# Attention scores of head pairs over 64 rows or over all 128, in a conditioned transformer block

**Trace summary.** One profiled execution on the slowest core, in us unless ns is written; L12 is line 12 of the kernel. 1 busy time (PEld: TensorE's weight loads), 2 busy tenths in 40 slices (PEclk: granted clock), 3 DMA queues, 4 the chain that ended last, 5 costly groups with the idle time before them and its releaser, 6 DMA issues.

```text
span 112.9 us, 2094 instructions; the slowest of 8 cores (110.9 to 112.9 us)
## 1 busy us (share of the span) xinstructions
PE 102.7 (91%) x749; PEld 81.9 (73%) x749; DVE 83.4 (74%) x205; ACT 58.4 (52%) x120; POOL 45.3 (40%) x68
## 2 busy tenths in 40 slices
PE   1709999979999999999999999999979999999990
PEld 1607999765899656678646666575759899999990
DVE  2793687997986887667888897979992696559711
ACT  4331580190462596375795675757696790325200
POOL 6700443741631084382991075199470055400000
DMA  3788899840000000000000000000000000020011
GB/s 82 209 223 280 197 276 304 294 176 9 0 0 0 0 0 0 3 6 0 3 0 0 6 0 0 0 6 0 0 3 0 6 0 0 0 93 6 0 46 46
DMA packets 4816, 6.42 MB, mean 57 GB/s; under 512 B 961, under 2 KB 3396, under 8 KB 4806
## 3 DMA queue, kind: packets, MB, share of 16 engines
q1 hardware_dynamic: 4768, 6.27, 18.5%
q0 software_dynamic: 32, 0.01, 0.1%
q10 hardware_dynamic: 6, 0.00, 0.0%
HBM read 5.76 MB, written 0.52 MB: 56 GB/s over the span
## 4 chain that ended last, share of the span: by engine, by line
PE 74%; DMA 9%; DVE 6%; issue 3%; SPq 2%; POOL 2%; ACT 1%; POOLq 0%; DVEq 0%
PE s L952 30%; PE mb L952 22%; PE po L952 10%; DMA prob<-in_wqkv 9%; PE mb L1080 4%; PE mb L1032 4%; PE s L1032 3%; DVE h_lo L721 1%; DVE aff L860 1%; POOL wqkv_lo L402 1%; DVE xh L714 1%; DVE h_hi L718 1%; POOL rstd L317 1%; PE mb L970 1%; ACT wqkv_hi L479 1%
## 5 line engine op out<-in xcount | busy, mean ns | idle before, releaser
L780 DVE TENSOR_REDUCE tok_q<-s 128x2 fp32r<-128x512 f32 x32 | 21.2, 685 | 4.1 <-PE s L952 3.9
L512 ACT ACTIVATE prob<-s 128x512 f32<-128x512 f32 x32 | 17.5, 597 | 6.7 <-PE s L952 6.4
L952 PE MATMUL s<-stk 64*128 64x256 f32 x128 | 18.8, 316 | 0.2 <-DVE tok_q L780 0.2
L952 PEld LDWEIGHTS s<-stk 64*128 64x128 f32 x128 | 12.6, 185 | 7.9 <-issue 5.0
L952 PE MATMUL mb<-w_hi,stk 128*128 128x256 f32 x64 | 12.0, 282 | 0.0
L952 PEld LDWEIGHTS mb<-w_hi,stk 128*128 128x128 f32 x64 | 10.0, 189 | 0.0
L583 ACT ACTIVATE prob<-s,vec 128x256 f32<-128x256 f32 x16 | 7.1, 470 | 5.3 <-PE s L952 5.3
L952 PE MATMUL po<-prob,val 128*32 128x256 f32 x128 | 9.8, 390 | 0.0
L952 PE MATMUL mb<-w_lo,stk 128*128 128x256 f32 x32 | 9.0, 281 | 0.0
L952 PE MATMUL s<-h_hi,w_hi 128*128 128x256 f32 x32 | 8.4, 282 | 0.0
L952 PE MATMUL s<-h_hi,w_lo 128*128 128x256 f32 x32 | 8.4, 283 | 0.0
(11 more groups left out here) (186 smaller groups left out, 248.1 us busy)
## 6 DMA issues: line engine op xcount, KB each, us to landing
ada_both<-in_ada SPq DMA_DIRECT2D x2, 512.0 KB, 9.1
w_raw<-in_w SPq DMA_DIRECT2D x1, 1024.0 KB, 12.4
wp_both<-in_w SPq DMA_DIRECT2D x1, 1024.0 KB, 5.6
prob<-in_wqkv SPq DMA_DIRECT2D x1, 768.0 KB, 9.9
wp_both<-in_wproj_t SPq DMA_DIRECT2D x1, 512.0 KB, 3.8
X<-in_x SPq DMA_DIRECT2D x2, 256.0 KB, 8.4
rows<-in_rows_late SPq DMA_DIRECT2D x1, 384.0 KB, 8.4
prob<-in_wo SPq DMA_DIRECT2D x1, 256.0 KB, 7.9
```

The lines of the kernel that those rows point to most:

```text
L512: nc.scalar.activation(prob[:, G % 2, h], score_bank(G, h), ACT.Exp, scale=1.0 / float(np.sqrt(HD))).then_inc(exped, 1)
L780: v.tensor_reduce(tok_q[:, b, :, head, ROW_MAX:ROW_MAX + 1], s1[:, h % 2], AX.X, ALU.max, negate=True).then_inc(maxed, 1)
L952: return nc.tensor.matmul(o, lhs, rhs, start=start, stop=stop, skip_group_check=True)
```

**Starting point.**

| what | value |
|---|---|
| time, median of 3 runs | 113.89 us (113.7 to 115.27) |
| profiled execution: its own time, span of the slowest core | 114.74 us, 112.9 us |
| granted TensorE clock, all cores | 1.0 |
| TensorE busy | 102.7 us, 91% |
| VectorE, ScalarE, GpSimd busy | 83.4 us, 58.4 us, 45.3 us |
| share of TensorE in the chain that ended last | 74% |

**Reference program.**

```python
h = _ada_norm(x, cond, ln1_g, ln1_b, ada1_w, ada1_b)       # x: (16, 256, 256)
q, k, v = (_split_heads(h @ w + b) for w, b in ...)         # 16 heads x 16
q = _apply_rotary(q, sin, cos); k = _apply_rotary(k, sin, cos)
scores = jnp.einsum('bhqd,bhkd->bhqk', q, k) / np.sqrt(HD)
scores = jnp.where(attn_mask[:, None, None, :], scores, -jnp.inf)
attn = jax.nn.softmax(scores, axis=-1)
out = jnp.einsum('bhqk,bhkd->bhqd', attn, v)
x = x + out.reshape(...) @ wo + bo
h = _ada_norm(x, cond, ln2_g, ln2_b, ada2_w, ada2_b)
return x + jax.nn.gelu(h @ ff_w1 + ff_b1) @ ff_w2 + ff_b2
```

**Patch.** The keys of a pair of heads are laid apart: for each head j a key tile holds its 64 rows and zeros in the other 64, zeroed once by GpSimd. A score is then one product over 128 rows, query stack by padded keys. A key stack is copied in two halves, so it takes two copies instead of one. The second sequence's query stacks are copied by VectorE and its key stacks, both halves, by ScalarE; the first sequence's first two key stacks have one half on each. The roundings of the first feed-forward weight move on ScalarE from the first sequence's stacks to the groups 1 to 4. Nine fillers around the stacks and four in the modulation go.

```diff
-WARM = {..., "modulation": 2, "stacks": 5, ...}
+WARM = {..., "modulation": 1, "stacks": 2, ...}
...
-        stk = sb("stk", [P, 2, PAIRS, TOK], F32R)
+        stk_q = sb("stk_q", [P, PAIRS, TOK], F32R)
+        apart = sb("apart", [P, 2, 2, KD, 2, SEQ], F32R)
+        apart_late = [h_parts[:, :, :, 0:SEQ], wq[:].rearrange("p k (i n) -> p k i n", i=2)]
...
-        STK_BY = [["act", "dve"] * 2 + ["act"] * 4, ["act", "dve", "dve", "act"] * 2]
+        STK_BY = [[("act",), ("dve", "act")] * 2 + [("act",), ("act", "act")] * 2, [("dve",), ("act", "act")] * 4]
...
+        def keys_apart(b, h, j):
+            return apart_late[j] if b and h == 0 else apart[:, 0 if b else h, j]
...
+        def stack_parts(b, u, engine):
+            h, t, a = UNITS[u]
+            if a == 0:
+                return [(stk_q[:, 4 * h:4 * h + 4, tile(b, t)],
+                         STK_BANK[b][u].rearrange("p (i n) -> p i n", i=4))] * (STK_BY[b][u] == (engine,))
+            src = STK_BANK[b][u].rearrange("p (k i n) -> p k i n", k=KD, i=2)
+            return [(keys_apart(b, h, j)[SLOT * j:SLOT * (j + 1), :, :, t * P:(t + 1) * P], src[SLOT * j:SLOT * (j + 1)])
+                    for j in range(2) if STK_BY[b][u][j] == engine]
...
+            for j in range(2):
+                gp.memset(apart[:, j].bitcast(F32), 0.0).then_inc(apart_zeroed, 1)
...
+            pool.wait_ge(emb_done, 2 * NB)
+            pool.wait_ge(v_done, 1)
+            for j in range(2):
+                gp.memset(apart_late[j].bitcast(F32), 0.0).then_inc(apart_zeroed, 1)
...
-            for i in range(W_QUARTERS):
-                upper_weight("1", i)
             stack(0, range(6, 8))
             for G in range(GROUPS):
...
                 stack(1, stacks[early:])
+                if 1 <= G <= W_QUARTERS:
+                    upper_weight("1", G - 1)
...
-                    a = mm(s1[:, j, t], stk[r, 0, p, tile(b, t)], stk[r, 1, p, seq(b)])
+                    a = mm(s1[:, j, t], stk_q[:, p, tile(b, t)], keys)
...
-                    a = mm(score_bank(G, h)[:, t], stk[r, 1, p, tile(b, t)], stk[r, 0, p, seq(b)])
+                    a = mm(score_bank(G, h)[:, t], keys[:, t * P:(t + 1) * P], stk_q[:, p, seq(b)])
```

More of the change, by code:

```diff
@@ L70 @@
 R_RMS, R_BV, R_BO, R_F2, R_N = 0, D, 2 * D, 3 * D, 4 * D
-WARM = {"mean": 10, "turn": 6, "affine": 3, "modulation": 2, "stacks": 5, "turn2": 6, "hidden": 5}
+WARM = {"mean": 10, "turn": 6, "affine": 3, "modulation": 1, "stacks": 2, "turn2": 6, "hidden": 5}
 def build(nc, x_in, cond, cond_t, mask, wproj_t, rows_early, rows_late, vecs, bias_row, rope, ident_in,
@@ L124, in build @@
         xh = sb("xh", [P, TT, D])
-        h_hi, h_lo = sb("h_hi", [P, KD, TOK], F32R), sb("h_lo", [P, KD, TOK], F32R)
+        h_parts = sb("h_parts", [P, 2, KD, TOK], F32R)
+        h_hi, h_lo = h_parts[:, 0], h_parts[:, 1]
         rot = sb("rot", [P, NT, 2, 2 * D])
@@ L138, in build @@
         on_hi, on_lo = sb("on_hi", [P, NP, SEQ], F32R), sb("on_lo", [P, NP, SEQ], F32R)
-        g_hi, g_lo = stk[:, 0], stk[:, 1]
+        g_hi, g_lo = stk_q, apart[:].rearrange("p h j k i n -> p (h j k i n)").rearrange("p (m n) -> p m n", m=MF)
         g = prob[:].rearrange("p u t j n -> p (u t j n)").rearrange("p (m n) -> p m n", m=MF)
@@ L185, in build @@
         tok_q_ready, tok_k_ready = sem("tok_q_ready"), [sem("tok_k_ready0"), sem("tok_k_ready1")]
-        slots_ready = sem("slots_ready")
+        slots_ready, apart_zeroed = sem("slots_ready"), sem("apart_zeroed")
         v_done, v_ready = sem("v_done"), sem("v_ready")
@@ L243, in tile @@
             return slice(b * SEQ + t * P, b * SEQ + (t + 1) * P)
+        def keys_apart(b, h, j):
+            return apart_late[j] if b and h == 0 else apart[:, 0 if b else h, j]
         def wait_stacked(eng, b, units):
             for e in ("act", "dve"):
-                n = (STK_BY[0] if b else []).count(e) + STK_BY[b][:units].count(e)
+                n = sum(by.count(e) for by in (STK_BY[0] if b else []) + STK_BY[b][:units])
                 if n:
                     eng.wait_ge(stk_ready[e], n)
+        def stack_parts(b, u, engine):
[6 more added lines that the diff above has]
+                    for j in range(2) if STK_BY[b][u][j] == engine]
         block = ctx.enter_context(nc.Block())
@@ L494, in stack @@
                 for u in units:
-                    if STK_BY[b][u] == "act":
-                        h, t, a = UNITS[u]
+                    for dst, src in stack_parts(b, u, "act"):
                         act.wait_ge(tq_done, 8 * b + u + 1)
-                        nc.scalar.copy(stk[:, a, 4 * h:4 * h + 4, tile(b, t)],
-                                       STK_BANK[b][u].rearrange("p (i n) -> p i n", i=4)).then_inc(stk_ready["act"], 1)
+                        if u % 2:
+                            act.wait_ge(apart_zeroed, 2 * (b + 1))
+                        nc.scalar.copy(dst, src).then_inc(stk_ready["act"], 1)
             def exp(G, h):
@@ L516, in put_maxima @@
                 act.wait_ge(mt_done, G + 1)
-                nc.scalar.copy(stk[:, 0, 2 * gr:2 * gr + 2, seq(b)],
+                nc.scalar.copy(stk_q[:, 2 * gr:2 * gr + 2, seq(b)],
                                flat(mb[0]).rearrange("p (i n) -> p i n", i=2)).then_inc(max_added, 1)
@@ L768, in stack @@
                 for u in units:
-                    if STK_BY[b][u] == "dve":
-                        h, t, a = UNITS[u]
+                    for dst, src in stack_parts(b, u, "dve"):
                         dve.wait_ge(tq_done, 8 * b + u + 1)
-                        v.tensor_copy(stk[:, a, 4 * h:4 * h + 4, tile(b, t)],
-                                      STK_BANK[b][u].rearrange("p (i n) -> p i n", i=4)).then_inc(stk_ready["dve"], 1)
+                        if u % 2:
+                            dve.wait_ge(apart_zeroed, 2 * (b + 1))
+                        v.tensor_copy(dst, src).then_inc(stk_ready["dve"], 1)
             def maxima(G, h):
@@ L1021, in stack @@
                     if b == 0:
-                        q, n = ((h_whole[1], 1), (rotated, 1), (rotated, 2), (h_whole[0], 1), (stk_ready["dve"], 1),
-                                (stk_ready["act"], 2), (stk_ready["act"], 3), (stk_ready["act"], 4))[u]
-                        pe.wait_ge(q, n)
+                        if u < 4:
+                            pe.wait_ge(*((h_whole[1], 1), (rotated, 1), (rotated, 2), (h_whole[0], 1))[u])
+                        else:
+                            wait_stacked(pe, 0, (2, 3, 5, 6)[u - 4])
                     elif u < 2:
@@ L1038, in scores_for_max @@
                 p, j = 2 * gr + h // 2, h % 2
-                r = slice(SLOT * j, SLOT * (j + 1))
+                keys = keys_apart(b, gr // 2, j)[:, p % 4 // 2, p % 2]
                 if h == 0 and gr % 2 == 0:
                     wait_stacked(pe, b, 4 * (gr // 2 + 1))
+                    pe.wait_ge(apart_zeroed, 2 * (b + 1))
                 if HG * G + h >= 2:
```

**Outcome.** Run time went up by 2.5%.

The kernel after takes 116.94 us (median of 4, 116.57 to 117.1) against 113.81 us before: ratio 1.0252, 95% interval 1.0209 to 1.0294, so slower.

What follows compares the result with a forecast made beforehand. The prediction took TensorE to set the time from 36.8 to 81 us. Whole-row products saving 2.5 us and fillers 1.5 sum to 4.0, less 0.8 given back: 110.6 us, range 109.0 to 112.5.

Steps and rivals of the forecast that it cites:

- Whole-row products save TensorE 2.5 us, net of the lost overlap: Score products on TensorE's chain, 36.8 to 81 us: 128 rows instead of 64 save a net 2.5 us.
- the lost overlap: Runs of eight score products: 64-row halves overlap, 0.68 us against 0.94; giving that up loses 0.26 per run, 1.3 in all.
- 1.1 + 2.6 - 1.3: TensorE's chain: six entries into runs of two save 1.1 us, seventeen exits save 2.6, five runs of eight lose 1.3.
- Thirteen fillers less give 1.5 us: TensorE's chain: thirteen fillers at 0.118 us removed give 1.5 us more, as the stacks are copied in time.
- The zeroing falls into GpSimd's idle time: GpSimd's zeroing of the key tiles was claimed to fall into its idle time; no cost was counted.
- 0.8 us are given back as ScalarE's copies and roundings push the exponentials: Groups 1 to 5: ScalarE's four more copies and four weight roundings make exponentials and TensorE wait, costing 0.8 us.
- The strongest way to the other side: Four groups each push exponentials by 1.05 us while long runs lose overlap: 4.2 us more against 4.0 gained, about 114.1 us.

**Why the prediction was wrong.**

The forecast was 110.6 us, faster; measured were 116.94 us, slower by 2.5%. The main cause is two stalls of TensorE that the change brought along with the products over 128 rows, shown by taking each away:

- **GpSimd's zeroing of two late key tiles runs beside VectorE's normalisation of the second sequence.** The pair of instructions takes 1.91 us instead of 0.73 (the first of them 1593 ns instead of some 408), TensorE waits 1.08 us for it, and in two or three of eight cores its clock then falls to half (0.50 from 38 to 40 us); a core where it fell is 1.3 us longer from the first scores to the first turning of maxima (8.70 against 7.39), and in each of the four executions the slowest core is such a one. With the zeroing moved nearly 9 us later and nothing else the kernel took 114.71 us: 2.2 us.
- **The second sequence's query stacks stand on VectorE ahead of maxima, and both key halves on ScalarE.** In the fourth group of heads TensorE's next scores come 1.4 us behind the transposes. With the query stacks on ScalarE and one key half on each engine the kernel took 115.13 us: 1.8 us. That edit changes both parts of the assignment, so their shares are not separated.

With both edits together the kernel took 112.67 us, 4.3 us less than the kernel after and 1.4% less than before (interval 0.6 to 2.3%). That is still 2 us above the forecast, so the two stalls explain why the change lost, and not all of the miss.

Step by step:

- *Whole-row products save TensorE 2.5 us, net of the lost overlap.* Right in kind, and nearly in size: with the products alone put back to 64 rows, the two cores at full clock were 2.1 us longer. The single prices came as read: two products between transposes took 0.24 us instead of 0.43, four transposes behind scores 0.44 instead of 0.59, and eight products in a row 0.95 instead of 0.68. The forecast's own terms, 1.1 + 2.6 - 1.3, add to 2.4 and not 2.5, a slip that decides nothing. The Trainium skill, "TensorEngine Tiling (Array Packing)", Key Properties, says that changing the tiling mode drains TensorE; the trace agrees that the change of shape costs: 0.19 us on entering 64-row work and 0.15 on leaving.
- *Thirteen fillers less give 1.5 us.* Without them the first scores came 0.75 us nearer (8.00 instead of 8.75 us behind the first rotation on VectorE), and TensorE lost that again waiting for the stretched normalisation. This step failed as a sum of durations: behind the fillers stood other engines' work. With the fillers back the kernel took 115.75 us, so with the zeroing in its place their absence cost 1.2 us, put down to the clock: at full clock a core of either kernel needs 54.8 us from that rotation to the transposes of the second norm. These 1.2 us are not to be added to the 2.2 us of the zeroing, as both take away the same fall of the clock.
- *The zeroing falls into GpSimd's idle time.* This is the step that failed worst. It was put at nothing and cost 2.2 us. It was idle time of GpSimd, but not of VectorE: whether an engine is free was asked, and not what runs beside it. The Trainium skill, "GPSIMD Engine Reference", Key points, says that GpSimd shares its SBUF interfaces with VectorE and contends with VectorE instructions in a 2-port perf mode or with two SBUF inputs. The trace agrees that they contend, 1593 ns for a normalisation that took 408 before; in which mode VectorE ran, no row shows.
- *0.8 us are given back as ScalarE's copies and roundings push the exponentials.* The place was right, the size and the item were not. The four roundings cost nothing that was found: with both stalls gone, putting them back early gave a ratio to before of 0.9914, against 0.9858 without that edit. The assignment of the copies gave back 1.8 us. VectorE has four copies of the second sequence before and after, but after the change they are its query stacks, which stand ahead of maxima that TensorE waits for (at 49.90 and 61.13 us). And with both stalls gone TensorE still waits 0.58 and 0.52 us, not for exponentials but for copies of key halves on ScalarE.
- *The strongest way to the other side,* the exponentials on ScalarE pushed by 1.05 us in each of four groups (114.1 us), named ScalarE's copies but also the roundings, and missed VectorE and the zeroing.

What stays open: with both stalls gone the stretch from the third to the eighth run of mixing products (55 to 68 us) is still 0.9 us longer than before (12.58 against 11.66), and the one ahead of it, from the first turning of maxima, gains nothing (14.57 against 14.64) though whole rows save 0.85 there. The two waits for key halves on ScalarE, 0.58 us in the earlier stretch and 0.52 in the later, where the kernel before waits for nothing, are part of it; a key stack takes two copies after the change instead of one. Whether fewer copies on ScalarE would give it back was not tried, and the rest has no shown cause.

**What to carry to other kernels.**

Work put into one engine's idle time has to be checked against what the engines beside it do then: 1.9 us of zeroing cost nothing at 43 us and 2.2 us at 34. Copies are not shared out by count: with the same number on each engine the time differed by 1.8 us, depending on which engine copied what, and in the slower one a copy stood ahead of the reduction that TensorE waited for. A filler on the chain is worth removing only if what it hid is ready; ask for that before counting it.

**What the hardware showed that was not expected.**

- Two zeroings of 128x1024 floats on GpSimd, 0.95 us each, stretched one normalisation on VectorE (tile to tile, 128x256) from 408 to 1593 ns, and the next, which began as they ended, took 396. With the fillers back it took 1252. Both times it ended 0.14 to 0.15 us behind the second zeroing, which fits an instruction that was held, not one that ran slowly. Moved beside maxima that VectorE reads from the score banks, it stretched nothing: they took 690 ns, and 693 without it.
- One wait of 1.08 us on TensorE was followed by half clock in some cores and not in others of the same execution; a wait of 0.43 us in the same place, with more work ahead of it, was followed by half clock in none.
- A copy of half the rows takes as long as one of all: ScalarE's 64x512 halves 0.57 to 0.59 us, its 128x512 stacks 0.59. Laying the keys apart doubles the copy time of every key stack.
